# A two-block network on one core: the first batch's attention scores in halves of two PSUM banks, in a new order of work

### Which function is being tuned?

```python
q = (x @ W_q + b_q)            # 16 heads of 8
k, v = split(y @ W_kv + b_kv)  # y: the context, 256 tokens
attn = softmax(rope(q) @ rope(k).T / sqrt(8))
x = x + gate * (merge(attn @ v) @ W_o + b_o)
```

### What does the change do?

In batch 0 a group of scores is cut in two: halves of two heads, in banks 4 and 5 or 6 and 7. Batch 0 has eight `by_query`, eight `max` and eight `score` steps of eight matmuls each; a maximum covers two banks, and one exponential belongs to each half. `by_query` and `score` of a half wait for the maximum or exponential two halves back instead of that of the last group. The other batches keep groups of four heads; the counts of the semaphores are shifted by `scored`. All four lists of `ORDER` are new. No other step is changed. Of the lists those parts stand here that begin the change or that are spoken of below; the rest differs in the same manner.

```diff
 ORDER = {
     "pe": """
-onehots0.0 token0.0 token0.1 token0.2 token0.3 token0.4 token0.5 token0.6 token0.7 mix0.0 turn_20.0 query0.0 turn_q0.0
-onehots1.0 by_query0.0 by_query0.1 token1.0 by_query0.2 token1.1 by_query0.3 token1.2 neg_max0.0 token1.3 score0.0
-token1.4 score0.1 value0.0 token1.5 score0.2 token1.6 value0.1 score0.3 token1.7 value0.2 mix1.0 value0.3 onehots2.0
-out_turn0.0 turn_21.0 query1.0 attend0.0 project0.0 turn_q1.0 token2.0 by_query1.0 turn_30.0 token2.1 gate0.0
-by_query1.1 token2.2 gate0.1 gate0.2 gate0.3 by_query1.2 token2.3 route10.0 gate0.4 token2.4 by_query1.3 gate0.5
-gate0.6 route20.0 neg_max1.0 token2.5 score1.0 token2.6 gate0.7 score1.1 value1.0 token2.7 score1.2 value1.1 mix2.0
-score1.3 value1.2 onehots3.0 down0.0 down0.1 gate0.8 gate0.9 turn_22.0 gate0.10 query2.0 gate0.11 gate0.12 value1.3
...
-down2.6 gate3.0 gate3.1 route13.0 gate3.2 route23.0 down2.7 gate3.3 gate3.4 gate3.5 down3.0 gate3.6 gate3.7 down3.1
...
+onehots0.0 token0.0 token0.1 token0.2 token0.3 token0.4 token0.5 token0.6 token0.7 mix0.0 onehots1.0 turn_20.0
+query0.0 token1.0 turn_q0.0 token1.1 by_query0.0 by_query0.1 token1.2 by_query0.2 token1.3 by_query0.3 token1.4
+by_query0.4 token1.5 by_query0.5 token1.6 by_query0.6 token1.7 by_query0.7 mix1.0 neg_max0.0 onehots2.0 score0.0
+score0.1 score0.2 score0.3 value0.0 score0.4 score0.5 turn_21.0 score0.6 value0.1 query1.0 score0.7 value0.2 turn_q1.0
+token2.0 value0.3 by_query1.0 out_turn0.0 token2.1 by_query1.1 attend0.0 project0.0 by_query1.2 token2.2 by_query1.3
+turn_30.0 token2.3 route10.0 token2.4 gate0.0 neg_max1.0 gate0.1 token2.5 score1.0 gate0.2 route20.0 gate0.3 score1.1
+token2.6 value1.0 score1.2 value1.1 token2.7 score1.3 value1.2 mix2.0 value1.3 gate0.4 onehots3.0 down0.0 gate0.5
+gate0.6 gate0.7 out_turn1.0 gate0.8 gate0.9 turn_22.0 down0.1 query2.0 gate0.10 gate0.11 turn_q2.0 token3.0 down0.2
...
+score2.2 down0.7 gate1.3 value2.1 score2.3 gate1.4 value2.2 gate1.5 turn_23.0 gate1.6 down1.0 gate1.7 down1.1 query3.0
...
+gate2.16 gate2.17 down2.5 gate2.18 turn_33.0 gate2.19 route13.0 gate2.20 gate3.0 down2.6 gate3.1 route23.0 gate3.2
+gate3.3 down2.7 gate3.4 gate3.5 down3.0 gate3.6 gate3.7 down3.1 gate3.8 gate3.9 gate3.10 down3.2 gate3.11 gate3.12
...
     "act": """
-onehots1.0 soft2.0 turn_q0.0 half1.0 half1.1 half1.2 neg_max0.0 half1.3 prob0.0 prob0.1 half1.4 prob0.2 prob0.3
-keep0.0 half1.5 soft2.1 prob0.4 prob0.5 keep0.1 half1.6 prob0.6 prob0.7 half1.7 keep0.2 keep0.3 onehots2.0 norms1_b1.0
-soft3.0 soft3.1 turn_21.0 attend0.0 turn_q1.0 half2.0 norms3_b0.0 turn_30.0 half2.1 silu0.0 half2.2 silu0.1 silu0.2
...
+soft2.0 turn_20.0 half1.0 turn_q0.0 half1.1 half1.2 half1.3 half1.4 half1.5 soft2.1 half1.6 half1.7 neg_max0.0
+onehots2.0 prob0.0 prob0.1 prob0.2 prob0.3 norms1_b1.0 prob0.4 turn_21.0 keep0.0 prob0.5 soft3.0 keep0.1 prob0.6
+prob0.7 keep0.2 turn_q1.0 half2.0 keep0.3 half2.1 attend0.0 half2.2 norms3_b0.0 turn_30.0 half2.3 route10.0 half2.4
+silu0.0 neg_max1.0 silu0.1 prob1.0 half2.5 prob1.1 prob1.2 prob1.3 route20.0 half2.6 keep1.0 soft3.1 prob1.4 prob1.5
...
+keep2.0 silu0.20 half3.6 prob2.2 prob2.3 half3.7 silu1.0 route11.0 silu1.1 silu1.2 prob2.4 prob2.5 norms1_b3.0 keep2.1
+route21.0 silu1.3 silu1.4 keep2.2 silu1.5 turn_23.0 silu1.6 silu1.7 prob2.6 prob2.7 silu1.8 keep2.3 turn_q3.0 silu1.9
+silu1.10 attend2.0 silu1.11 silu1.12 silu1.13 silu1.14 silu1.15 silu1.16 silu1.17 silu1.18 norms3_b2.0 silu1.19
...
     "dve": """
-weigh0.2 weigh0.3 place0.5 weigh0.4 place0.6 weigh0.5 place0.7 weigh0.6 where1.0 weigh0.7 pair1.0 where1.1 weight1.0
-norms10.0 best2.0 pair1.1 where2.0 weight1.1 rope0.0 best2.1 pair2.0 groups1.0 max0.0 place1.0 place1.1 max0.1
-weigh1.0 place1.2 max0.2 weigh1.1 place1.3 max0.3 neg_max0.0 weigh1.2 place1.4 weight2.0 weigh1.3 place1.5 where2.1
-weigh1.4 pair2.1 place1.6 weigh1.5 place1.7 weight2.1 weigh1.6 best3.0 best3.1 weigh1.7 where3.0 where3.1 pair3.0
-norms11.0 pair3.1 groups2.0 place2.0 attend0.0 place2.1 weight3.0 rope1.0 norms30.0 weight3.1 weigh2.0 max1.0 weigh2.1
-place2.2 place2.3 max1.1 weigh2.2 place2.4 max1.2 weigh2.3 place2.5 weigh2.4 max1.3 neg_max1.0 route20.0 place2.6
-weigh2.5 place2.7 weigh2.6 rank0.0 weigh2.7 norms12.0 gather0.0 groups3.0 place3.0 place3.1 gather0.1 rope2.0
...
+weigh0.1 where1.1 place0.4 weigh0.2 place0.5 weigh0.3 place0.6 weigh0.4 place0.7 weigh0.5 weight1.0 weigh0.6 weigh0.7
+pair1.1 best2.0 where2.0 weight1.1 norms10.0 pair2.0 best2.1 groups1.0 where2.1 place1.0 pair2.1 rope0.0 place1.1
+place1.2 weigh1.0 weight2.0 weigh1.1 max0.0 place1.3 max0.1 weigh1.2 place1.4 max0.2 weigh1.3 place1.5 max0.3 weigh1.4
+place1.6 weigh1.5 max0.4 place1.7 weigh1.6 max0.5 max0.6 weigh1.7 weight2.1 max0.7 neg_max0.0 best3.0 norms11.0
+where3.0 groups2.0 best3.1 pair3.0 place2.0 place2.1 rope1.0 where3.1 place2.2 weigh2.0 max1.0 attend0.0 weigh2.1
+max1.1 norms30.0 max1.2 place2.3 weigh2.2 place2.4 weigh2.3 max1.3 neg_max1.0 place2.5 pair3.1 weigh2.4 weight3.0
+place2.6 weigh2.5 route20.0 place2.7 weigh2.6 weight3.1 weigh2.7 rank0.0 norms12.0 gather0.0 groups3.0 attend1.0
...
     "pool": """
-look_a0.1 cands1.0 cands1.1 look_a1.0 gap1.0 look_a1.1 norms10.0 cands2.0 gap1.1 look_a2.0 number1.0 cands2.1 gap2.0
-addb0.0 look_a2.1 gap2.1 number2.0 cands3.0 cands3.1 look_a3.0 look_a3.1 norms11.0 gap3.0 addb1.0 gap3.1 norms30.0
...
+look_a0.1 cands1.0 look_a1.0 gap1.0 cands1.1 gap1.1 look_a1.1 cands2.0 number1.0 norms10.0 cands2.1 look_a2.0 gap2.0
+look_a2.1 gap2.1 number2.0 cands3.0 addb0.0 norms11.0 cands3.1 gap3.0 look_a3.0 norms30.0 times0.0 gap3.1 look_a3.1
...
@@ -307,6 +307,13 @@
         G_BANK = [4 + n % 4 for n in range(2 * EH)]
         EARLY = 4
         WARM = 3
+        HALVES = (0,)
+
+        def shares(b):
+            return 8 if b in HALVES else 4
+
+        def scored(b):
+            return sum(shares(x) for x in range(b))
...
             def prob(b, k):
                 g, half = b * 4 + k // 2, k % 2
                 table("exp", ACT.Exp)
-                act.wait_ge(sem("s2_psum"), g + 1)
...
             def max_(b, g):
-                v.wait_ge(sem("s1_psum"), b * 4 + g + 1)
-                v.tensor_reduce(mx[:, :, 4 * g:4 * g + 4].rearrange("p t r -> p r t"),
-                                ps[:, 4:8, :].rearrange("p r (t k) -> p r t k", t=2), AX, ALU.max)\
+                v.wait_ge(sem("s1_psum"), scored(b) + g + 1)
+                w, at = (2, 2 * (g % 2)) if b in HALVES else (4, 0)
+                c = w * g
+                v.tensor_reduce(mx[:, :, c:c + w].rearrange("p t r -> p r t"),
+                                ps[:, 4 + at:4 + at + w, :].rearrange("p r (t k) -> p r t k", t=2), AX, ALU.max)\
                     .then_inc(sem("mx_ready"), 1)
 
             def neg_max(b, _):
-                v.wait_ge(sem("mx_ready"), b * 4 + 4)
+                v.wait_ge(sem("mx_ready"), scored(b + 1))
...
+            def part(b, g):
+
+                if b in HALVES:
+                    return g // 2, (2 * (g % 2), 2 * (g % 2) + 1)
+                return g, range(4)
+
             def by_query(b, g):
 
-                if g == 0:
+                if g < shares(b) // 4:
                     pe.wait_ge(sem("QT_ready"), b + 1)
                 else:
-                    pe.wait_ge(sem("mx_ready"), b * 4 + g)
+                    pe.wait_ge(sem("mx_ready"), scored(b) + g - shares(b) // 8)
+                k, rows = part(b, g)
                 for t in range(2):
-                    for r in range(4):
+                    for r in rows:
                         row = slice(HW * r, HW * r + HW)
-                        i = mm(ps[:, 4 + r, t * 256:t * 256 + 256], QT[row, g, t * P:t * P + P], KT[row, g, b * L:b * L + L])
+                        i = mm(ps[:, 4 + r, t * 256:t * 256 + 256], QT[row, k, t * P:t * P + P], KT[row, k, b * L:b * L + L])
                 i.then_inc(sem("s1_psum"), 1)
 
...
             def score_(b, g):
 
-                if g == 0:
+                if g < shares(b) // 4:
                     pe.wait_ge(sem("mT_ready"), b + 1)
                 else:
-                    pe.wait_ge(sem("p_ready"), 8 * b + 2 * g)
+                    pe.wait_ge(sem("p_ready"), 8 * b + (g - 1 if b in HALVES else 2 * g))
+                j, rows = part(b, g)
                 for k in range(2):
-                    for r in range(4):
+                    for r in rows:
                         row = slice(HW * r, HW * r + HW)
-                        i = mm(ps[:, 4 + r, k * 256:k * 256 + 256], KT[row, g, b * L + k * P:b * L + k * P + P], QT[row, g, :])
+                        i = mm(ps[:, 4 + r, k * 256:k * 256 + 256], KT[row, j, b * L + k * P:b * L + k * P + P], QT[row, j, :])
                 i.then_inc(sem("s2_psum"), 1)
```

(20 more changed lines are left out.)

58 lines of the change are left out of this document (26 added, 32 removed).

### What does the profiler show before the change?

How to read it: one execution, slowest core, us unless ns; L and a number is a source line. 1 busy time by engine, 2 the same in 40 slices (tenths; PEclk the granted TensorE clock), 3 DMA queues, 4 the chain that set the end, 5 groups by cost and what they waited for, 6 DMA issues and landing times.

```text
span 462.8 us, 7976 instructions
## 1 busy us (share of the span) xinstructions
PE 381.2 (82%) x2812; PEld 293.8 (63%) x2812; DVE 331.8 (72%) x1235; ACT 193.8 (42%) x393; POOL 108.9 (24%) x221
## 2 busy tenths in 40 slices
...
DVE  6996575999999999999998385866416543344533
...
PEclk9989897985565555766589999999999999999999
...
GB/s 220 336 220 0 1 1 2 1 157 2 1 1 0 2 0 1 1 1 1 1 0 2 1 2 1 1 3 12 1 1 1 0 13 2 1 0 1 11 1 11
DMA packets 5773, 11.80 MB, mean 25 GB/s; under 512 B 2021, under 2 KB 4326, under 8 KB 5223
## 3 DMA queue, kind: packets, MB, share of 16 engines
...
HBM read 10.78 MB, written 0.52 MB: 24 GB/s over the span
## 4 chain that ended last, share of the span: by engine, by line
PE 39%; DVE 9%; ACT 3%; issue 3%; POOL 1%; POOLq 0%; DVEq 0%; ACTq 0%
PE ps L1193 37%; DVE Y L1027 2%; DVE Xb L1035 1%; PE ps L1435 1%; DVE mx L1097 1%; ACT L564 1%; ACT Sb L694 1%; DVE sb_downT L1017 1%; DVE Sb L1167 1%; DVE xnb L1157 0%; DVE HDb L1052 0%; ACT probs L651 0%; POOL rs L441 0%; ACT xnb L627 0%; PE ps L1515 0%
## 5 line engine op out<-in xcount | busy, mean ns | idle before, releaser
L1193 PE MATMUL ps<-dnb,Sb 128*128 128x128 f32 x448 | 57.1, 279 | 3.9 <-DVE xnb L1157 1.5
L1193 PEld LDWEIGHTS ps<-dnb,Sb 128*128 128x128 f32 x448 | 53.2, 192 | 9.8 <-issue 7.1
L1193 PE MATMUL ps<-Y,Xb 128*128 128x32 f16 x512 | 39.9, 250 | 18.8 <-DVE Xb L1035 13.2
L1193 PEld LDWEIGHTS ps<-Y,Xb 128*128 128x128 f16 x512 | 36.9, 164 | 27.3 <-DVE Xb L1035 18.3
L694 ACT ACTIVATE Sb<-ps 128x256 f32<-128x256 f32 x84 | 31.3, 380 | 41.5 <-PE ps L1193 41.4
L471 ACT ACTIVATE Sb<-ps 128x256 f32<-128x256 f32 (+2 forms) x54 | 26.6, 494 | 43.7 <-PE ps L1193 32.3
L1193 PE MATMUL ps<-ctxTb,sb_guT 128*128 128x256 f32 x168 | 44.0, 396 | 0.8 <-DVE Sb L1167 0.7
L1035 DVE TENSOR_TENSOR Xb<-sb_downT,iox 128x2048 f16<-128x2048 f16 x32 | 40.4, 1274 | 4.6 <-PE ps L1193 4.4
L1193 PE MATMUL ps<-Xb,sb_guT 128*128 128x256 f32 x168 | 43.1, 398 | 0.3
L1097 DVE TENSOR_REDUCE mx<-ps 128x8 f32<-128x2048 f32 x16 | 36.6, 2289 | 5.0 <-PE ps L1193 4.7
L1157 DVE SCALAR_TENSOR_TENSOR xnb<-ps,score,xnb 128x128 f32<-128x128 f32 x56 | 17.0, 345 | 31.4 <-PE ps L1193 31.3
...
## 6 DMA issues: line engine op xcount, KB each, us to landing
...
```

Of the source, the lines that this page charges most:

```text
L1193: return pe.matmul(o, l, r, start=start, stop=stop)
```

### What were the times without the change?

| | |
|---|---|
| Median of 3 runs | 465.67 us (465.56 to 467.3) |
| The profiled execution | 464.96 us |
| Its span in the trace | 462.8 us |
| TensorE busy, matmuls | 381.2 us (82%) |
| VectorE busy | 331.8 us (72%) |
| ScalarE busy | 193.8 us (42%) |
| GpSimd busy | 108.9 us (24%) |
| Mean granted TensorE clock | 0.856 of full |

### Did it help?

The edit saved 1.1% of the run time.

The changed kernel takes 460.48 us (median of four runs, 459.25 to 461.33), the one before 465.62 beside it: ratio 0.9888, 95% interval 0.9861 to 0.9914, so faster by 5.1 us. The forecast was 462.8, in the right direction and at half the size of this gain. The changed kernel's profiled execution took 460.86 us, its span is 458.9. One later execution, in e11, took 562.56 us at a mean clock of 0.62 and is counted nowhere.

A forecast was written before the change was run, and what follows sets the result against it. VectorE's order was taken to bound the kernel to about 255 us, then TensorE's remaining work. +0.2 for the middle, -2.4 for the tail and -0.3 for a full-clock chance gave -2.5: 462.8 us, range 457.5 to 469.0.

The forecast's parts named there:

- What bounds: Whole kernel: VectorE's order of work sets the pace up to about 255 us, afterwards the TensorE work still left.
- VectorE's reductions: Batch 0's maxima: eight reductions of 1024 columns at 1.22 us replace four at 2.29, adding 0.6 us on VectorE.
- TensorE's side of the halves: Batch 0's scores: same number of matmuls, and eight more semaphore steps fall into TensorE idle time, so 0 us.
- the rival in which they don't: Batch 0's scores: the second half still waits for the first maximum; `neg_max0.0` unchanged, no time of its own, no chance given.
- Part 2: Batch 0's attention: `neg_max0.0` 23 us later, at about 196; then VectorE waits 2.9 us for TensorE at half clock.
- Part 3: First gate to `mix2.0`: gate starts at 235.9 instead of 230.3; mix at about 257.5, -1.6 us; middle +0.2 in all.
- +1.8: TensorE work left at `mix2.0`: four gates fewer done, one scores and one value step more, costing 1.8 us.
- Part 4: After `mix2.0`: three TensorE waits and a few tenths removed, 3.6 us, a third coming back elsewhere: -2.4 us.
- Table loads: ScalarE: two table loads more than 29, 3.0 us with their small activations, costed at nothing while TensorE has other work.
- No change: Rival, chance 0.32: head start lost in idle before `mix2.0`, tail waits reappear at other steps; +0.2 and -1, 464.2 us.
- slower: Rival, chance 0.22: gates wait for SiLU behind ScalarE's exponentials in batches 2 and 3; 5.7 us on top, 468.2.
- Much faster: Rival, chance 0.1, part of the faster case: batch 0's scores at full clock and a clean tail, 458.7 us.

The follow-up runs named there:

- e11: The changed kernel run again without edit, in a later set: 462.83 us, ratio to the kernel before 0.9929.
- e1: The changed kernel with its new order, but batch 0's scores in whole groups instead of halves: 459.3 us, ratio to the kernel before 0.9865.
- e5: The changed kernel run again without edit, in another later set: 464.12 us, ratio to the kernel before 0.9943.
- e7: The new order with whole groups (e1), with `query2.0` moved ahead of `down0.1` on TensorE: 458.94 us, ratio to the kernel before 0.9878.
- e12: The new order with whole groups (e1) run again without edit: 458.91 us, ratio to the kernel before 0.9863.
- e2: The kernel before, in its old order, with batch 0's scores in halves placed where the whole group stood: 465.41 us, ratio 0.9994.
- e3: The changed kernel, halves included, up to `mix2.0`, then the remaining steps in the old order: 462.04 us, ratio to the kernel before 0.9931.

### Why the prediction came out as it did

**What bounds.** The two regimes were read rightly, but slice 22 of the earlier trace rows has an 8: VectorE is nine tenths busy in every slice to 243 us, not to 255. No number hangs on it.

**VectorE's reductions.** Right. Groups of the changed kernel, 120 to 260 us (count, busy, mean ns, idle before):
```profile
L1106 DVE TENSOR_REDUCE mx<-ps 128x4 f32<-128x1024 f32 x8 | 9.7, 1218 | 0.0
L1106 DVE TENSOR_REDUCE mx<-ps 128x8 f32<-128x2048 f32 x4 | 9.2, 2288 | 0.1
```
1.22 us was worked out from the slope between 64 and 2048 columns, and the half costs 1.218.

**TensorE's side of the halves.** "Matmuls are the same in number", so no cost: the number was right and the conclusion wrong. A half alone takes the time of a whole, 6.2 us more for batch 0. It didn't show in these profiles because VectorE sets the pace there: TensorE was busy 12.30 us at 165:180 in the changed kernel and 10.30 in e1, and A is no longer. Right in the sum by its cover, not by its reason. That the halves overlap is shown by the two that ran before any maximum was taken; the rival in which they don't is out.

**Part 2, the delay of batch 0.** `neg_max0.0` at 196 forecast, 196.75 measured in a profile whose start is 1.65 us later: right. From there I had VectorE wait 2.9 us for a TensorE at half clock, and `attend0.0` at 223.2, that is 123.8 us after `onehots0.0`. In the first profile it came after 120.9. This is the step that failed there. TensorE's timeline where I had put the half clock:
```profile
209.60 1.13 PE L1202 MATMUL ps<-Sb,KTb 32*128 32x256 f32 x8 [0.75 <-ACT probs L658]
```
and VectorE's timeline where I had put the waits:
```profile
217.67 1.23 DVE L1042 TENSOR_TENSOR Xb<-sb_downT,iox 128x2048 f16<-128x2048 f16 x1 [0.30 <-PE ps L1202]
...
223.16 0.42 DVE L1054 TENSOR_TENSOR Sb<-Sb,ps 128x256 f32<-128x256 f32 x1 [0.35 <-ACT Sb L618]
```
`soft3.0` did hold ScalarE, for 1.99 us:
```profile
213.01 0.26 ACT L590 ACTIVATE ex_<-dd 128x64 f32<-128x64 f32 x1 [1.99 <-POOL dd L420]
```
But TensorE had been at half clock shortly before (0.77 over 195:210), so it still had query projections and a value to do, was busy 13.89 of 15 us at 210:225 and kept its full clock (1.00).

The same kernel did otherwise in its other two profiles. In e5 and e11 TensorE ran at 0.97 and 1.00 over 195:210 and was done with that work early. `soft3.0` then held ScalarE 3.8 and 4.5 us, TensorE stood idle 1.4 and 2.2 for the copy behind it and fell to half clock, and VectorE waited 1.9 for the token, in both: the chain of my part 2, step by step. e5's ScalarE, TensorE and VectorE:
```profile
211.66 0.26 ACT L590 ACTIVATE ex_<-dd 128x64 f32<-128x64 f32 x1 [3.76 <-POOL dd L420]
```
```profile
212.33 1.40 PE L1202 MATMUL ps<-probs,V 128*32 128x256 f32 x16 [1.40 <-ACT Sb L478]
214.16 1.94 PE L1444 MATMUL ps<-sb_ident,Sb 128*128 128x128 f32 x8 [0.43 <-ACT probs L658]
```
```profile
217.17 1.23 DVE L1042 TENSOR_TENSOR Xb<-sb_downT,iox 128x2048 f16<-128x2048 f16 x1 [1.89 <-PE ps L1202]
```
`attend0.0` came 121.8 and 122.2 us after `onehots0.0` there, and A is 0.9 and 1.3 longer than in the first profile. In e7, which has the same head without halves, TensorE was at half clock from 208 to 216 us, VectorE waited 2.5 us at this place:
```profile
218.88 1.23 DVE L1042 TENSOR_TENSOR Xb<-sb_downT,iox 128x2048 f16<-128x2048 f16 x1 [2.46 <-PE ps L1202]
```
`attend0.0` came after 124.3, and A is 2.6 longer than in e1. So the 2.9 us are no property of the list of steps. It is a wait of 0.3 to 2.5 us that depends on where the clock was low just before; I had entered one case of it as if it were the only one. What makes one execution take one course and the next another, no run shows.

**Part 3, the check at `mix2.0`.** Forecast 1.6 us earlier, measured from `onehots0.0` 4.3 earlier (159.70 to 155.38), 3.4 and 3.0 in e5 and e11, 3.4 and 3.3 in e1 and e12, and 0.8 in e7. For the first profile, by its own terms, 257.0 less the 2.9 that weren't there is 254.1, and 254.6 for the mix with the 0.5 I had laid between: 155.2 behind `onehots0.0`, against 155.4 measured. The text had said that a mix before 255 would prove it wrong; with the later start taken off (1.65) it was at 254.8. The `+1.8` for work left over was right: four gates fewer, one score and one value more. The idle time before the mix was smaller than forecast: of the 20.25 us from the first gate to the mix TensorE is busy 18.24, so 2.0 us instead of some 4.

**Part 4, the tail.** Forecast: -2.4. From the mix to the end the changed kernel takes 202.45 us, before 203.68: -1.2, with 1.8 of work more, so -3.0 for order and clock together. Where the clock stays at full in B (e1, e5, e12: 24.65 and 176.2), it is 200.85: -2.8, or -4.6 without the extra work. The three waits that I named are gone as said: that of `value1.3`, that of `down0.1` behind `down0.0` and that at `route23.0`. In their place came 1.9 us before `down0.1` and 0.9 before `score3.0`, more than the third (1.2) that I had allowed. What I hadn't in the sum is in C: it is 4.5 us shorter, 1.9 of it work moved into B and 1.0 fewer waits, and most of the rest is clock. Before had a granted clock of 0.89 at 415:430 in its trace, where three gates took 4.43 us; the new order has 1.00. A mean clock of 0.99 over C comes again in both experiments with the old tail (e2, e3, C 180.4), so it belongs to that order and not to one execution.

**Table loads.** Costed at nothing. They are 31 against the 29 of the earlier trace rows:
```profile
L571 ACT ACT_TABLE_LOAD x31 | 39.8, 1283 | 0.5
```
TensorE waits for ScalarE only once after the mix, for 0.9 us, so the two more cost at most that.

**The sum.** -2.5 forecast, -5.1 measured. In the profile A gives -4.3, B +3.3, C -4.5: -5.5, of which the later start takes 1.65 back. Forecast were -1.6, and +1.8-2.4 = -0.6 for B and C together, against -1.2. So in this profile the largest miss is in A, the waits at half clock. The forecast of 462.8 lies close to the mean of the changed kernel's 27 executions, 462.4, closer than to the first four. That isn't all merit: the sum took the waits of part 2 at full size, left out what the halves cost and the shorter C, and added 0.3 instead of the 0.7 us by which it put the median above the profiled execution.

**The rivals.** *No change* and *slower* didn't come: the exponentials' round trips show no ring of waits at the gates (L701 is in no wait after the mix in the changed kernel). The ring is also looser than I wrote: a gate waits for the SiLU two gates back, not for the last. *Much faster* named 458.7, by scores at full clock and a clean tail. Its first half is what happened in the first profile. The order-only kernel's medians (459.3 and 458.9) are about that number, but by luck: its tail wasn't clean (1.9 and 0.9 us of new waits), and what made up for them was C.
